# Wide self-attention in halves of eight heads, with fp32r high and low parts in its projections and output

### Which function is being tuned?

```python
# x: (64, 64, 256), normalised rows; N_HEADS, D_HEAD = 16, 128
q = rmsnorm((x @ wq.T) by heads, q_norm_w); k = rmsnorm((x @ wk.T) by heads, k_norm_w)
v = (x @ wv.T) by heads
q, k = apply_rope(q), apply_rope(k)   # the kernel applies one factor to each (head, channel)
scores = 50.0 * jnp.tanh(einsum('bhtd,bhsd->bhts', q, k) * 128 ** -0.5 / 50.0)
attn = softmax(where(causal, scores, -inf))
out = einsum('bhts,bhsd->bhtd', attn, v) by rows
x = x + out @ wo.T
```

### What does the change do?

The sixteen heads of a tile are done as two halves of eight, so that a slot, the unit of the new loop, is half a tile with six chunks (four of queries and keys, two of values). The projection weights, the output weights, the transposed rows and the attention result are each kept as an fp32r high part and an fp32r remainder. Each f32 product of projections and output becomes three fp32r products: high by high, high by low, low by high. ScalarE makes the high parts by a copy and VectorE the remainders by a subtraction, once for weights and in every slot for the attention result. The attention weights lie in a zeroed tile of 128 keys by 128 queries for each head, with the two batches in its diagonal blocks, so that one matmul for each head serves both batches. The scaled heads, the masked weights and the reciprocals are written in place, and the orders of all engines are new.

```diff
-QK_CHUNKS = 2 * D_H * D_D // CHUNK
-CHUNKS = 3 * D_H * D_D // CHUNK
...
+D_G = D_H // 2
+QK_CHUNKS = 4
+CHUNKS = 6
+D_SLOTS = 2 * TILES
+
+
+def chunk_columns(half, c):
+
+    kind, part = divmod(c, 2)
+    first = (kind * D_H + half * D_G) * D_D + part * CHUNK
+    return slice(first, first + CHUNK)
...
+def slots(eng, work):
+
+    for s in range(4):
+        work(Slot(0, s))
+    with eng.Fori(1, D_SLOTS // 4 - 1) as i:
+        for s in range(4):
+            work(Slot(i, s))
+    for s in range(4):
+        work(Slot(D_SLOTS // 4 - 1, s))
+    for s in range(2):
+        work(Slot(D_SLOTS // 4, s))
...
-        w_qkv = sb("w_qkv", [P, KT, CHUNKS * CHUNK])
-        w_out = sb("w_out", [P, D_H, E])
+        with s.nc.sbuf_tensor("d_w_raw", [P, KT, 3 * D_H * D_D], F32) as w_raw, \
+                s.nc.sbuf_tensor("d_wo_raw", [P, D_H, E], F32) as wo_raw:
+            pass
+        w_lo, wo_lo = sb("w_lo", [P, KT, 3 * D_H * D_D], F32R), sb("wo_lo", [P, D_H, E], F32R)
+        w_hi, wo_hi = sb("w_hi", [P, KT, 3 * D_H * D_D], F32R), sb("wo_hi", [P, D_H, E], F32R)
...
-        xT = [sb(f"xT{v}", [P, KT, P]) for v in two]
+        x_hi, x_lo = [[sb(f"x_{n}{v}", [P, KT, P], F32R) for v in two] for n in ("hi", "lo")]
...
+        vv = [sb(f"vv{v}", [P, D_G, D_D]) for v in two]
+        qkT = sb("qkT", [P, 2 * D_G, P])
+        ex = sb("ex", [P, D_G, N])
+        pn = sb("pn", [P, D_G, P])
+        o_hi, o_lo = [sb(f"o_{n}", [P, D_G, P], F32R) for n in ("hi", "lo")]
         ps_chunk = [ps(f"ps_chunk{v}", [P, 512]) for v in two]
         ps_heads = [ps(f"ps_heads{v}", [P, 512]) for v in two]
-        ps_sd = [ps(f"ps_sd{v}", [P, 8, N]) for v in two]
-        ps_one = ps("ps_one", [P, 512])
+        ps_sd = ps("ps_sd", [P, D_G, N])
+        ps_x = ps("ps_x", [P, 512])
+        ps_y = ps("ps_y", [P, 512])
+        sq = [sb("sq0", [P, 4, D_D]), ps("sq1", [P, 4, D_D])]
...
                 wait(pe, chunk_freed, n - 1)
-                if c == 0:
-                    pe.wait_ge(one_freed, q.number(ONE, "X", 0) + 1)
-                if isinstance(n, int) and n < CHUNKS:
-                    pe.wait_ge(chunk_loaded[c], 16)
-                for k in range(KT):
-                    mm = pe.matmul(ps_chunk[c % 2][:, :], xT[q.parity][:, k, :], w_qkv[:, k, c * CHUNK:(c + 1) * CHUNK],
-                                   start=(k == 0), stop=(k == 1))
+                if c == 0 and q.half == 0:
+                    pe.wait_ge(x_ready, q.tile + 1)
+                if q.known and q.r < 2:
+                    pe.wait_ge(w_ready, n + 1)
+                cols = chunk_columns(q.half, c)
+                hi, lo = x_hi[q.parity], x_lo[q.parity]
+                terms = [(x, w, k) for k in range(KT) for x, w in ((hi, w_hi), (hi, w_lo), (lo, w_hi))]
+                for i, (x, w, k) in enumerate(terms):
+                    mm = pe.matmul(ps_chunk[c % 2][:, :], x[:, k, :], w[:, k, cols],
+                                   start=(i == 0), stop=(i == len(terms) - 1))
                 mm.then_inc(chunk_filled, 1)
...
+            def scores(unit):
+                wait(pe, pn_ready, 2 * unit)
+                pe.wait_ge(t_freed, 4 * unit + 4)
+                for h in range(D_G):
+                    for b in two:
+                        t = slice(64 * b, 64 * b + 64)
+                        mm = pe.matmul(ps_sd[t, h, :], qkT[:, D_G + h, t], qkT[:, h, t], start=True, stop=True)
+                mm.then_inc(s_filled, 1)
+
+            def sums(unit):
+                pe.wait_ge(tanh_ready, unit + 1)
+                pe.wait_ge(pm_ready, unit + 1)
+                pe.matmul(ps_sd[:, :, :].rearrange("p h q -> p (h q)"), ones2[:, :],
+                          ex[:, :, :].rearrange("p h q -> p (h q)"), start=True, stop=True).then_inc(d_filled, 1)
+
+            def values(q):
+                unit = q.r - 2
+                pe.wait_ge(pn_ready, 2 * unit + 2)
+                for i in two:
+                    pe.wait_ge(t_freed, 4 * (unit + 1) + 3 + i if q.scores else 4 * unit + 3 + i)
+                    for h in range(4 * i, 4 * i + 4):
+                        mm = pe.matmul(ps_heads[i][:, (h % 4) * P:(h % 4 + 1) * P], vv[q.half][:, h, :], pn[:, h, :],
+                                       start=True, stop=True)
+                    mm.then_inc(o_filled, 1)
 
             def output(q):
...
+                unit = q.r - 2
+                if q.half == 0:
+                    wait(pe, y_freed, q.tile - 1)
+                if q.known and q.r == 2:
+                    pe.wait_ge(wo_ready, 2)
+                for i in two:
+                    pe.wait_ge(o_freed, 2 * unit + i + 1)
+                    terms = [(o, w, h) for h in range(4 * i, 4 * i + 4)
+                             for o, w in ((o_hi, wo_hi), (o_hi, wo_lo), (o_lo, wo_hi))]
+                    for n, (o, w, h) in enumerate(terms):
+                        mm = pe.matmul(ps_y[:, 0:E], o[:, h, :], w[:, D_G * q.half + h, :],
+                                       start=(q.half == 0 and i == 0 and n == 0),
+                                       stop=(q.half == 1 and i == 1 and n == len(terms) - 1))
+                mm.then_inc(y_filled, 1)
+
+            turn_x(0)
+
+            def work(q):
+                if q.scores:
+                    turn_heads(q.r - 1, 2)
+                if q.projects:
+                    chunk(q, 0)
+                if q.scores:
+                    turn_heads(q.r - 1, 3)
+                if q.projects:
+                    chunk(q, 1)
+                if q.scores:
+                    scores(q.r - 1)
+                if q.finishes:
+                    values(q)
+                if q.projects:
+                    chunk(q, 2)
+                if q.more:
+                    turn_x(q.tile + 1)
+                if q.scores:
+                    sums(q.r - 1)
+                if q.projects:
+                    chunk(q, 3)
+                if q.finishes:
+                    output(q)
+                if q.projects:
+                    turn_heads(q.r, 0)
+                    chunk(q, 4)
+                    turn_heads(q.r, 1)
+                    chunk(q, 5)
+            slots(pe, work)
...
+            def split_w(c):
+                act.wait_ge(w_loaded[c], 16)
+                act.activation(w_hi[:, :, order[c]], w_raw[:, :, order[c]], ACT.Copy).then_inc(w_hi_ready, 1)
...
+            def high_values(unit, i):
+                act.wait_ge(o_filled, 2 * unit + i + 1)
+                wait(act, y_filled, unit)
+                act.activation(o_hi[:, 4 * i:4 * i + 4, :].rearrange("p h t -> p (h t)"), ps_heads[i][:, :], ACT.Copy)\
+                   .then_inc(o_hi_ready, 1)
...
+            def rest_of_w(c):
+                dve.wait_ge(w_hi_ready, c + 1)
+                cols = order[c]
+                dve.tensor_tensor(w_lo[:, :, cols], w_raw[:, :, cols], w_hi[:, :, cols].bitcast(F32), ALU.subtract)\
+                   .then_inc(w_ready, 1)
...
+            def low_values(unit, i):
+                dve.wait_ge(o_hi_ready, 2 * unit + i + 1)
+                dve.tensor_tensor(o_lo[:, 4 * i:4 * i + 4, :].rearrange("p h t -> p (h t)"), ps_heads[i][:, :],
+                                  o_hi[:, 4 * i:4 * i + 4, :].rearrange("p h t -> p (h t)").bitcast(F32),
+                                  ALU.subtract).then_inc(o_freed, 1)
+
+            def reciprocals(unit):
+                dve.wait_ge(d_filled, unit + 1)
+                dve.reciprocal(ps_sd[:, :, :], ps_sd[:, :, :]).then_inc(rden_ready, 1)
+
+            def divide(unit):
+                dve.wait_ge(rden_ready, unit + 1)
+                wait(dve, o_filled, 2 * unit)
+                for b in two:
+                    t = slice(64 * b, 64 * b + 64)
+                    dve.tensor_tensor(pn[t, :, t], ex[t, :, :], ps_sd[t, :, :], ALU.mult).then_inc(pn_ready, 1)
+
...
+            rest_of_x(0, 0)
+            rest_of_w(1)
+
+            def work(q):
+                if q.projects:
+                    sum_squares(q, 0)
+                    sum_squares(q, 1)
+                    scale_heads(q, 0)
                 if q.finishes:
+                    low_values(q.r - 2, 0)
+                if q.projects:
+                    scale_heads(q, 1)
                 if q.finishes:
+                    low_values(q.r - 2, 1)
+                if q.more:
+                    dve.wait_ge(x_filled, q.tile + 1)
+                    normalised(core, dve, xn[:, :], q.tile + 1).then_inc(xn_ready, 1)
+                if q.projects:
+                    sum_squares(q, 2)
+                if q.more:
+                    rest_of_x(q.tile + 1, 1 - q.parity)
+                if q.scores:
+                    reciprocals(q.r - 1)
+                if q.projects:
+                    scale_heads(q, 2)
+                    sum_squares(q, 3)
+                if q.scores:
+                    divide(q.r - 1)
+                if q.projects:
+                    scale_heads(q, 3)
+                if q.finishes and q.half == 1:
```

(276 more changed lines are left out.)

56 lines of the change are left out of this document (18 added, 38 removed).

### Where does the old version spend its time?

How to read it: one execution, slowest core, us unless ns; L and a number is a source line. 1 busy time by engine, 2 the same in 40 slices (tenths; PEclk the granted TensorE clock), 3 DMA queues, 4 the chain that set the end, 5 groups by cost and what they waited for, 6 DMA issues and landing times. The chain is left out here.

```text
span 4188.9 us, 77300 instructions
## 1 busy us (share of the span) xinstructions
PE 3578.6 (85%) x25621; PEld 2449.9 (58%) x25622; DVE 2172.1 (52%) x3687; ACT 1701.6 (41%) x3254; POOL 1324.8 (32%) x2363
## 2 busy tenths in 40 slices
PE   5888688888793796999999999999979898879584
PEld 3665455555493563566666666666665555548574
DVE  6888577777436443444444444444436656652212
ACT  2444355555410113455455455455524444442110
POOL 1222233333100342222222222222227666650213
PEclk8788689989797556999999999999969989989787
DMA  1000122222101334000000000000002222212134
GB/s 52 0 0 0 34 60 59 62 60 59 51 28 53 79 92 148 1 0 0 0 0 0 0 0 0 0 0 0 1 23 63 59 58 57 59 49 80 44 129 132
DMA packets 145025, 166.61 MB, mean 40 GB/s; under 512 B 32418, under 2 KB 109870, under 8 KB 144928
## 3 DMA queue, kind: packets, MB, share of 16 engines
q1 hardware_dynamic: 136208, 145.53, 12.2%
q0 software_dynamic: 8720, 19.81, 1.7%
HBM read 67.05 MB, written 27.00 MB: 22 GB/s over the span
## 5 line engine op out<-in xcount | busy, mean ns | idle before, releaser
L2016 PE MATMUL d_ps_chunk<-d_w_qkv,d_xT 128*128 128x512 f32 x1536 | 714.1, 599 | 0.6 <-ACT d_xT L2099 0.6
L2218 DVE TENSOR_REDUCE d_ss<-d_sq 128x4 f32<-128x512 f32 x256 | 175.4, 685 | 766.3 <-ACT d_sq L2120 766.3
L2016 PEld LDWEIGHTS d_ps_chunk<-d_w_qkv,d_xT 128*128 128x128 f32 x1536 | 275.9, 191 | 258.0 <-issue 251.4
L1131 POOL TENSOR_SCALAR_AFFINE_SELECT e_pT<-e_pT 128x128 f32<-128x128 f32 (+1 forms) x1024 | 325.4, 354 | 187.4 <-ACT e_pT L1038 175.6
L2180 POOL TENSOR_SCALAR d_ms<-d_ss 128x4 f32<-128x4 f32 x256 | 49.4, 193 | 996.1 <-DVE d_qk L2226 626.2
L1038 ACT ACTIVATE b_pT<-b_ps_sT 128x1024 f32<-128x1024 f32 x256 | 262.0, 1023 | 215.7 <-PE b_ps_sT L936 215.7
L2116 ACT ACTIVATE d_raw<-d_ps_chunk 128x512 f32<-128x512 f32 x256 | 152.9, 597 | 426.3 <-PE d_ps_chunk L2016 425.8
L1038 ACT ACTIVATE e_pT<-e_ps_sT 128x768 f32<-128x768 f32 x256 | 207.4, 810 | 272.1 <-PE e_ps_sT L936 271.9
L1209 DVE TENSOR_REDUCE b_mx<-b_ps_scores 128x4 fp32r<-128x1024 f32 x256 | 303.1, 1221 | 16.6 <-PE b_ps_scores L918 12.4
L2056 PEld LDWEIGHTS d_ps_heads<-d_pn,d_vv 64*128 64x128 f32 x2048 | 245.5, 195 | 98.2 <-issue 73.3
L1209 DVE TENSOR_REDUCE e_mx<-e_ps_scores 128x4 fp32r<-128x768 f32 x256 | 240.3, 957 | 107.1 <-PE e_ps_scores L918 98.9
(11 more groups left out here) (299 smaller groups left out, 7049.2 us busy)
## 6 DMA issues: line engine op xcount, KB each, us to landing
b_qk<-b_parts SPq DMA_DIRECT2D x384, 64.0 KB, 2.1
e_qk<-e_parts SPq DMA_DIRECT2D x384, 64.0 KB, 2.1
e_w_gu<-in_moe_w_gu SPq DMA_DIRECT2D x32, 352.0 KB
moe_rows<-s_rows SPq DMA_DIRECT2D x64, 128.0 KB, 2.0
d_w_qkv<-in_L1a_w_qkv SPq DMA_DIRECT2D x12, 512.0 KB, 9.4
e_w_gu<-in_moe_w_gu SPq DMA_DIRECT2D x8, 768.0 KB
e_w_down<-in_moe_w_down SPq DMA_DIRECT2D x32, 176.0 KB
x_rows<-in_x SPq DMA_DIRECT2D x8, 512.0 KB, 7.3
```

The costliest lines, as they stand in the source:

```text
L1131: cut = pool.affine_select(cols, cols, [[0, 2], [step, count]], ALU.is_ge, 0.0, base=64 if (half, first) == (0, 0) else 0, channel_multipl ...
L2016: mm = pe.matmul(ps_chunk[c % 2][:, :], xT[q.parity][:, k, :], w_qkv[:, k, c * CHUNK:(c + 1) * CHUNK], start=(k == 0), stop=(k == 1))
L2218: dve.tensor_reduce(ss[c % 2][:, :], sq[c % 2][:, :, :], AX.X, ALU.add).then_inc(ss_ready, 1)
```

### What were the times without the change?

| what | us |
|---|---|
| median of 3 runs | 4182.68 (4172.45 to 4183.47) |
| profiled execution, its own time | 4190.87 |
| span of its profile | 4188.9 |
| TensorE (PE) busy over the span | 3578.6 (85%) |
| VectorE (DVE) busy | 2172.1 (52%) |
| ScalarE (ACT) busy | 1701.6 (41%) |
| wide-attention stage, first chunk matmul to last | 1637.2 to 3034.7 |

### What was predicted before the run?

TensorE was taken to bound the changed stage, busy 1378 of 1398 us. Savings of 8.6 us a tile, 275 over 32 tiles, and 15 added for weights gave 4182 - 275 + 15, about 3920 us, between 3835 and 4030.

### Did it help?

The kernel now needs 5.5% less time.

| what | before | after |
|---|---|---|
| median, us | 4182.68 | 3949.68 (3948.44 to 3951.74, 3 runs) |
| ratio after to before | | 0.9451, 95% interval 0.9428 to 0.9474 |
| span of the profiled execution | 4188.9 | 3950.1 |
| the loop: first to last chunk matmul | 1637.2 to 3034.7 (1397.5) | 1635.1 to 2838.6 (1203.5) |
| the drain: from there to the last moments of the stage | to 3094.5 (59.8) | to 2860.1 (21.5) |

The kernel is 5.5% faster, 233 us. Of the 238.8 us between the two spans, 194 lie in the loop and 38 in the drain after it. The remaining 6.5 lie ahead of the loop and behind the drain.

The account below looks back on a forecast made before the run.

Parts of the forecast that it names:

- the three parts that change: TensorE, per tile: chunks 3.7 us less, output projection 1.2 less, padded values 3.7 less; 275 us over 32 tiles.
- The matmul terms: TensorE's fp32r matmuls: 0.235 us for 512 columns, about 0.12 for 256; padded values 4.0 us a tile.
- a floor of 0.215: Least time taken for a 512-column fp32r matmul: half an f32 matmul record's spacing, 0.215 us.
- a ceiling of 0.33: Most time taken for a 512-column fp32r matmul: 0.33 us, in proportion to 0.245 for 384 columns.
- The rival: TensorE: fp32r time grows with columns, chunks 23.5 us; with 1 us waits in 64 slots about 4260; slower 0.06.
- the chain on VectorE "fits": VectorE some 23 us of a 35 us tile; scores to scaled heads close in 17 us, one or two slack.
- The 15 us: Twelve subtractions on the weights at the start, costing about 15 us once.

### Why the forecast held, and where its sum was off

The forecast was 3920 us, between 3835 and 4030; it came out at 3950, a gain of 233 us where about 260 was named.

**The main cause is TensorE's time, as forecast.** TensorE bounds this stage (busy 1378 us of 1398 before), and the change gives it cheaper matmuls. Its busy time in the loop fell by 273 us, where the forecast counted 275 for the three parts that change. With the fp32r products alone taken back to f32 the kernel took 4093.6 us, with the padded values alone taken back 4078.6, and with both taken back 4174.2, against 3949.7 changed and 4182.7 before. By the order in which they are taken away the fp32r products are worth 96 to 144 us and the padding 81 to 129, and the two together 225 of the 233. The halves and the new orders, which make up most of the diff, were worth 9 in the run with both taken back, in which the copies and subtractions for high and low parts were still made. What they would give without that work was not measured.

**The matmul terms were nearly exact.** The forecast put the fp32r matmul of 512 columns at 0.235 us, between a floor of 0.215 and a ceiling of 0.33; its starts lie 0.232 apart. It put that of 256 columns at 0.12 (0.119 measured), and the values of a tile at 4.0 us (3.6). Six fp32r matmuls take 1.39 us where two f32 ones took 1.72. The Trainium skill, "FP8 and Floating Point Precision", section TensorE Precision Notes, counts a true f32 product as four passes, high and low halves in every combination. Three products for four passes would be 0.75; the ratio measured here, 1.39 to 1.72, is 0.81. The rival, a time in proportion to 0.245 us for 384 columns (0.33 for 512), by which the kernel would have ended at about 4260, falls with the same starts, 0.232 us apart.

**The step that failed is that the chain on VectorE "fits" with one or two microseconds of slack, so that no new wait in the loop was counted.** The forecast took the scores, sums and scaled heads as the path that must close. That one nearly did (TensorE's waits for the mask came to 18.3 us, those for the turned heads to 15.2), but another did not: the normalised rows of the next tile stood behind scaling and the new subtractions in VectorE's order, and TensorE waited 1.85 us for them in nearly every tile, 59.4 us in all. With only that step moved to the head of VectorE's slot the kernel took 3906.0 us, 44 less. A 70% busy engine was not the limit; its order was. The loop of the changed kernel gave 194 us, where the forecast had 260; with the step moved it gave 249. The 15 us that the forecast set aside for splitting the weights at the start were not measured apart; TensorE's waits for the weights' low parts came to 5.8.

**A gain that the forecast left out hid part of this.** The drain, from the last projection to the last moments of the stage, went from 59.8 to 21.5 us. The unit still to be worked off is half as large, and TensorE spends less of it at 1.2 GHz, its lower level (granted clock 0.71 in the drain before, 0.92 after). With the halves alone, on the old kinds of matmul, the drain was 27.8 us, so 32 of the 38 come from the halves. In that run the loop grew by 18 us, with 23.6 us of waits for rows in it, which is why the halves bring so little by themselves. So two errors of opposite sign, 66 us too much in the loop and 38 too little in the drain, partly cancelled: that the forecast came within 30 us of the measured time is in part luck.

**What stays open.** The slow scaling on VectorE (1.76 us for 0.69 beside GpSimd's mask) accounts for at most 1.07 of the 1.85 us for which the rows were late. It was not taken away on its own. How the 129 us of the padding divide between the matmuls and the clock is only estimated (97 us longer values and some 75 of clock, less 55 of waits that went), since the run without padding issued the 16 matmuls of a half, 32 records of 64 by 64, in one stretch, and the clock fell behind it. What makes the clock fall there stays open.

### What carries over to other kernels?

Price a change of matmul kind by the distance of starts of such matmuls elsewhere in the same trace, and bound it from both sides; here that gave the main term within 2%. When an engine gets shorter work, walk through every wait that it has on an in-order engine, also those that have slack today: an early, cheap step that stands late in that order (here 0.4 us of normalising) can cost more than the heavy one. And look at the fill and the drain apart from the loop: the size of a pipeline's unit is paid there once in full, and here in part at the lower clock.

### What did the runs show of the hardware?

- TensorE's clock fell while it was busy. With padding alone taken back, the values of a half are 32 matmul records of 64 by 64 in one stretch of 3.3 us, and the next chunk ran at 1.2 GHz, in a loop in which TensorE was busy 99% (granted clock 0.92). In the kernel before, with the same kind of matmul in four groups of 2.00 us between chunks, the clock stayed at 1.00. The stretch alone does not decide it: with the f32 products taken back as well, the chunk behind the same stretch ran at full clock in one half (1.98 us) and mostly at the lower level in the next (3.30 us, granted clock 0.59 from 2228.2 to 2231.2):

```profile
2202.77 3.39 PE L2048 MATMUL d_ps_heads<-d_pn,d_vv 64*128 64x64 f32 x32
2206.09 1.98 PE L2012 MATMUL d_ps_chunk<-d_w_hi,d_x_hi 128*128 128x512 f32 x4
...
2224.89 3.39 PE L2048 MATMUL d_ps_heads<-d_pn,d_vv 64*128 64x64 f32 x32
2228.21 3.30 PE L2012 MATMUL d_ps_chunk<-d_w_hi,d_x_hi 128*128 128x512 f32 x4
```

- VectorE and GpSimd held each other up. In the loop's first half tile, where no mask runs yet, VectorE's scaling took 0.69 us; in the second it began 0.06 us after GpSimd's mask and took 1.76, ending 0.55 after the mask's end at 1664.29. A little earlier it was the other way round: GpSimd's inverse root, 1.01 us as a rule, began while VectorE made two low parts of the weights and took 1.86, ending 0.86 after their end at 1652.51. A subtraction of VectorE that reads one of its two inputs from PSUM (d_ps_heads, at 2226.88) kept its 0.69 us beside an inverse root of 1.01 (at 2226.57). The two engines' timelines:

```profile
1645.35 0.69 DVE L2282 TENSOR_TENSOR d_raw<-d_raw,d_rr 128x512 f32<-128x512 f32 x1 [0.91 <-POOL d_rr L2213]
...
1650.16 2.35 DVE L2239 TENSOR_TENSOR d_w_lo<-d_w_raw,d_w_hi 128x1024 fp32r<-128x1024 f32 x2
...
1663.08 1.76 DVE L2282 TENSOR_TENSOR d_raw<-d_raw,d_rr 128x512 f32<-128x512 f32 x1 [0.30 <-POOL d_rr L2213]
```

```profile
1651.51 1.86 POOL L2213 TENSOR_TENSOR d_rr<-d_ms,d_power 128x4 f32<-128x4 f32 x1
...
1663.02 1.27 POOL L2217 TENSOR_TENSOR d_ex<-d_ex,d_causal 128x512 f32<-128x512 f32 x1
```

The Trainium skill, "SBUF — State Buffer", section "SBUF: two separate sides", says that a VectorE operation with two SBUF inputs and a GpSimd operation that reads SBUF share a port pair, which whoever starts first holds for its whole instruction while the other blocks. The trace agrees in both directions: of two such operations, the one that began second finished 0.55 or 0.86 us after the first, not in its own length from its start.
